# Late bands split between two tiles' rows, maxima three groups ahead and two heads at a time, rows in one transfer, fused code bits

### What does this kernel compute?

```
xn = layernorm(x)
q = (xn @ Wq) in 32 heads of 16;  k, v = xn @ Wkv, one head of 16 shared by all
scores = q k^T / 4 + slope_h * (kpos - qpos), causal
attention = softmax(scores) v @ Wo
idx[o, i] = sum over p < 4 of ((qweight[p, o, i // 32] >> (i % 32)) & 1) << p
y_l = xn @ lut4[o, idx[o, i]]^T      (y_h, of 8 bits, where |xn| > 64) + bias
x = x + attention + y
```

### What was edited?

Queue order, distance, pairs, and fewer bit instructions.

- SP sends the rows of tile 0, 14 of the late placements (n = 4, 5), the rows of tile 1, the other 14 (n = 6, 7), the rows of tile 2, and then Wo. ACT splits Wo at the end of tile 2 instead of tile 1.
- `MORE = 3`: the maxima run three groups ahead, so 12 heads of tile 1 stand ahead of the first scores (8 before), and the turn and split of tile t+1's maxima come in group (t, 5).
- Where there are four slots (tiles up to 3), DVE reduces two heads with one instruction, `pair_max`; it waits for both and frees both. Tiles beyond keep one head at a time. In the group of the split DVE reduces heads 0 and 1 first, then normalises, splits, and reduces 2 and 3.
- `mrows` is 96 partitions x 128, and the three rows go in one DMA of 24 KB.
- Shift and mask of the bit planes are one `scalar_tensor_tensor` for each k (four in all, not chained, group 1); shift and join are one for each of three levels (chained, group 2). The codes are taken in groups 3 and 5, and the cast to `idx` is POOL's, ahead of its code steps.

```diff
-        mrows = sb("mrows", [H0, 3, P], BF16)
+        mrows = sb("mrows", [3 * H0, P], BF16)
-        MORE = 2
+        MORE = 3
             def load_wo():
-                sp.wait_ge(idx_ready, 1)
+                sp.wait_ge(idx_made, 2)
                 sp.dma_start(woraw, a["wo0"].rearrange("(c p) n -> p c n", p=P)).then_inc(wo_in, 16)
             for t in range(ST):
                 sp.wait_ge(m_split, 3 * t + 3)
                 if t:
-                    sp.wait_ge(m_rows, 48 * t)
-                for i in range(3):
-                    sp.dma_start(qstack[K_ROWS + i:K_ROWS + i + 1, :, t * P:(t + 1) * P], mrows[:, i, :]).then_inc(m_rows, 16)
-                if t == 0:
-                    for n in range(QT, NQ):
+                    sp.wait_ge(m_rows, 16 * t)
+                sp.dma_start(qstack[K_ROWS:K_ROWS + 3, :, t * P:(t + 1) * P], mrows[:]).then_inc(m_rows, 16)
+                if t < 2:
+                    for n in range(QT + 2 * t, QT + 2 * t + 2):
                         place_q(n)
+                elif t == 2:
                     load_wo()
...
-                if t == 1:
+                if t == 2:
                     act.wait_ge(wo_in, 16)
...
-            def shift_planes():
+            def mask_planes():
...
                 for k in range(4):
-                    bit_op(nc.vector.tensor_scalar(shifted[:, :, k, :], planes, k, None, ALU.logical_shift_right))
+                    bit_count.inc(nc.vector.scalar_tensor_tensor(out=shifted[:, :, k, :], in0=planes, scalar=k, in1=ones,
+                                                                 op0=ALU.logical_shift_right, op1=ALU.bitwise_and))
...
                 for level in range(1, 4):
-                    bit_op(nc.vector.tensor_scalar(shifted[:, level, :, :], shifted[:, level, :, :], level, None, ALU.logical_shift_left))
-                bit_op(nc.vector.tensor_tensor(shifted[:, 0:2, :, :], shifted[:, 0:2, :, :], shifted[:, 2:4, :, :], ALU.bitwise_or))
-                bit_op(nc.vector.tensor_tensor(shifted[:, 0, :, :], shifted[:, 0, :, :], shifted[:, 1, :, :], ALU.bitwise_or))
+                    bit_op(nc.vector.scalar_tensor_tensor(out=shifted[:, 0, :, :], in0=shifted[:, level, :, :], scalar=level,
+                                                          in1=shifted[:, 0, :, :], op0=ALU.logical_shift_left, op1=ALU.bitwise_or))
...
+            def pair_max(t, h, j):
+                dve.wait_ge(m_filled, h + (t * H0 + 2))
+                width = (t + 1) * P
+                nc.vector.tensor_reduce(negm[:, t % 2, bass.ds(h, 2)], ps[:, j:j + 2, 0:width], AX.X, ALU.max, negate=True).then_inc(m_free, 2)
             def maxima(t, hg, js=range(4)):
-                for j in js:
-                    head_max(t, hg * 4 + j, j)
+                if m_slots(t) == 4:
+                    for j in js[0::2]:
+                        pair_max(t, hg * 4 + j, j)
+                else:
+                    for j in js:
+                        head_max(t, hg * 4 + j, j)
...
-                first = (0,) if turns_maxima(t, hg) else range(4)
+                first = (0, 1) if turns_maxima(t, hg) else range(4)
...
-            pool.wait_ge(idx_ready, 1)
+            for half in range(2):
+                pool.wait_ge(codes_taken, half + 1)
+                nc.gpsimd.tensor_copy(idx[:].rearrange("p (w j) -> p w j", j=32)[:, :, 16 * half:16 * half + 16], taken).then_inc(idx_made, 1)
+            pool.wait_ge(idx_made, 2)
```

More of the change, by code:

```diff
@@ L217, in layer0 @@
         bits = woraw.rearrange("p c n -> p (c n)").bitcast(I32)
+        shifted = bits[:, 0:16 * DT * WORDS].rearrange("p (l k w) -> p l k w", l=4, k=4)
+        taken = bits[:, 16 * DT * WORDS:32 * DT * WORDS].rearrange("p (w j) -> p w j", j=16)
         norm = Norm(nc, ctx, keep, "l0_", xn, bank)
@@ L276, in layer0 @@
         acc_copied, acc_turned, norm_step, head_done = (sem(n) for n in ("acc_copied", "acc_turned", "norm_step", "head_done"))
-        bit_step, idx_ready, hot_made, wl_step, waited = (sem(n) for n in ("bit_step", "idx_ready", "hot_made", "wl_step", "waited0"))
+        bit_step, codes_taken, idx_made, hot_made, wl_step, waited = (
+            sem(n) for n in ("bit_step", "codes_taken", "idx_made", "hot_made", "wl_step", "waited0"))
         wl_turned, wl_high, wl_low = sem("wl_turned"), sem("wl_high"), sem("wl_low")
@@ L502, in t_scores @@
                 if t and hg == 0 and kt == 0:
[L503 removed]
+                    pe.wait_ge(m_rows, 16 * (t + 1))
                 out = ps[:, score_bank(n, t), :].rearrange("p (h q) -> p h q", h=4)
@@ L575, in _ @@
                 m_scores(1, h, h % 4)
-            pe.wait_ge(m_rows, 48)
+            pe.wait_ge(m_rows, 16)
             t_scores(0, 0, 0)
@@ L857, in shift_planes @@
                 dve.wait_ge(esq_ready, ST)
+                dve.wait_ge(bit_step, bit_count.n)
                 planes = qw[:, 0:4, :, :].rearrange("p l c w -> p l (c w)")
+                ones = nibble[:, 0:1].unsqueeze(2).to_broadcast([P, 4, DT * WORDS])
                 for k in range(4):
-                    bit_op(nc.vector.tensor_scalar(shifted[:, :, k, :], planes, k, None, ALU.logical_shift_right))
-            def mask_planes():
-                flat = bits[:, 0:16 * DT * WORDS]
-                bit_op(nc.vector.tensor_tensor(flat, flat, nibble[:, 0:1].to_broadcast([P, 16 * DT * WORDS]), ALU.bitwise_and))
+                    bit_count.inc(nc.vector.scalar_tensor_tensor(out=shifted[:, :, k, :], in0=planes, scalar=k, in1=ones,
+                                                                 op0=ALU.logical_shift_right, op1=ALU.bitwise_and))
@@ L872, in take_codes @@
             def take_codes(half):
+                if half:
+                    dve.wait_ge(idx_made, half)
                 for i in range(4):
-                    bit_op(nc.vector.tensor_scalar(taken[:, :, 4 * i:4 * i + 4].rearrange("p w k -> p k w"), shifted[:, 0, :, :],
-                                                   4 * (4 * half + i), 15, ALU.logical_shift_right, ALU.bitwise_and))
-                bit_op(nc.vector.tensor_copy(idx[:].rearrange("p (w j) -> p w j", j=32)[:, :, 16 * half:16 * half + 16], taken))
+                    ins = nc.vector.tensor_scalar(taken[:, :, 4 * i:4 * i + 4].rearrange("p w k -> p k w"), shifted[:, 0, :, :],
+                                                  4 * (4 * half + i), 15, ALU.logical_shift_right, ALU.bitwise_and)
@@ L879, in code_steps @@
+                ins.then_inc(codes_taken, 1)
             def code_steps(hg):
                 if hg == 1:
-                    shift_planes()
+                    mask_planes()
                 elif hg == 2:
-                    mask_planes()
-                elif hg == 3:
                     join_planes()
[L887 to L890, removed]
+                elif hg in (3, 5):
+                    take_codes(hg // 4)
@@ L914, in split_max @@
                 if t:
[L915 removed]
+                    dve.wait_ge(m_rows, 16 * t)
                 src = ps[0:H0, TURNB, 0:P]
[L917 removed]
+                nc.vector.tensor_copy(mrows[0:H0, :], src).then_inc(m_split, 1)
                 dve.wait_ge(m_split, 3 * t + 1)
[L919 removed]
+                nc.vector.tensor_tensor(mrest, src, mrows[0:H0, :], ALU.subtract).then_inc(any_step, 1)
                 dve.wait_ge(any_step, 1 + t + (t > 0))
[L921 removed]
+                nc.vector.tensor_copy(mrows[H0:2 * H0, :], mrest).then_inc(m_split, 1)
                 dve.wait_ge(m_split, 3 * t + 2)
[L923 removed]
+                nc.vector.tensor_tensor(mrows[2 * H0:3 * H0, :], mrest, mrows[H0:2 * H0, :], ALU.subtract).then_inc(m_split, 1)
             def normalise(t, hg):
@@ L955, in group @@
                 if turns_maxima(t, hg):
-                    if beside:
-                        maxima(*beside, (1,))
                     split_max(t + 1)
```

5 lines of the change are left out of this document (2 added, 3 removed).

### What did one profiled run look like?

The page is one execution under the profiler, slowest core; times in us unless marked ns, Lnnn a source line. Parts: engine busy times, 40 slices in busy tenths (PEclk is TensorE's granted clock), DMA queues, the critical chain, the costliest instruction groups (busy, mean ns, idle before and its releaser), DMA issues. The chain is left out here.

```text
span 1784.4 us, 32078 instructions
## 1 busy us (share of the span) xinstructions
PE 1653.3 (93%) x10959; PEld 1276.0 (72%) x10959; DVE 1122.4 (63%) x1951; ACT 708.3 (40%) x1483; POOL 812.6 (46%) x806
## 2 busy tenths in 40 slices
PE   6767999999789999999999999999999999989999
PEld 4433444448568878878878878878878878867887
DVE  7867788604666676676576576576676676644333
ACT  4424556671135335325325325425325415432221
POOL 4089999100463363364364354355255264234331
PEclk9878999999899999999999999999999999989999
DMA  6540000000210000001001001001001002012101
GB/s 127 61 59 3 2 2 2 2 8 7 69 30 19 13 25 25 12 19 30 10 17 35 3 17 42 1 19 42 1 19 36 7 18 54 1 48 61 47 14 48
DMA packets 36417, 47.08 MB, mean 26 GB/s; under 512 B 12117, under 2 KB 18485, under 8 KB 36261
## 3 DMA queue, kind: packets, MB, share of 16 engines
q1 hardware_dynamic: 36282, 45.11, 10.6%
HBM read 37.56 MB, written 2.10 MB: 22 GB/s over the span
## 5 line engine op out<-in xcount | busy, mean ns | idle before, releaser
L1558 DVE TENSOR_TENSOR ptnl<-ps,ptnh 128x512 fp32r<-128x512 f32 (+1 forms) x320 | 203.8, 637 | 135.8 <-ACT ptnh L1476 130.1
L1476 ACT ACTIVATE ptnh<-ps 128x512 fp32r<-128x512 f32 (+1 forms) x320 | 177.6, 555 | 268.3 <-PE ps L1402 265.1
L71 PE MATMUL ps<-xth,wh 128*128 128x512 f32 (+1 forms) x560 | 225.5, 403 | 5.7 <-POOL wl L2019 4.1
L73 PE MATMUL ps<-xth,wl 128*128 128x512 f32 (+1 forms) x560 | 222.6, 398 | 0.0
L72 PE MATMUL ps<-xtl,wh 128*128 128x512 f32 (+1 forms) x560 | 222.4, 397 | 0.0
L904 DVE TENSOR_REDUCE negm<-ps 128x1 f32<-128x256 f32 (+12 forms) x224 | 178.2, 819 | 59.1 <-PE ps L473 51.3
L1546 DVE TENSOR_REDUCE negm<-ps 128x1 f32<-128x768 f32 (+3 forms) x224 | 183.4, 819 | 33.8 <-PE ps L1380 31.1
L71 PE MATMUL ps<-ptnh,vh 128*128 128x256 f32 x576 | 183.8, 319 | 10.3 <-DVE ptnl L1558 9.8
L715 ACT ACTIVATE pt<-ps 128x512 f32<-128x512 f32 x226 | 131.4, 597 | 91.8 <-PE ps L506 63.8
L73 PE MATMUL ps<-ptnh,vl 128*128 128x256 f32 x576 | 161.3, 280 | 0.0
L72 PE MATMUL ps<-ptnl,vh 128*128 128x256 f32 x576 | 160.7, 279 | 0.0
(11 more groups left out here) (227 smaller groups left out, 3838.8 us busy)
## 6 DMA issues: line engine op xcount, KB each, us to landing
raw<-in_w SPq DMA_DIRECT2D x48, 256.0 KB, 2.6
raw<-in_wo SPq DMA_DIRECT2D x32, 256.0 KB, 2.6
qstack<-qpart SPq DMA_DIRECT2D x40, 128.0 KB, 7.0
raw<-in_gate_main SPq DMA_DIRECT2D x10, 256.0 KB, 2.7
raw<-in_up_main SPq DMA_DIRECT2D x10, 256.0 KB, 2.8
raw<-in_down_main SPq DMA_DIRECT2D x10, 256.0 KB, 2.7
resid<-in_x SPq DMA_DIRECT2D x4, 512.0 KB, 5.4
out<-resid SPq DMA_DIRECT2D x8, 256.0 KB, 2.0
```

Source lines behind the costliest of these rows:

```text
L71: pe.matmul(out, lh, rh, start=first, stop=False)
L73: return pe.matmul(out, ll, rh, start=False, stop=last)
L1476: nc.scalar.activation(ptnh[:, i % PT_RING, 0:w], ps[:, b, 0:w], ACT.Copy).then_inc(high_ready, 1)
L1558: nc.vector.tensor_tensor(ptnl[:, i % PT_RING, 0:w], ps[:, b, 0:w], ptnh[:, i % PT_RING, 0:w].bitcast(F32), ALU.subtract).then_inc(low_rea ...
```

### How long did it take before?

| engine | busy us in the span | share |
|---|---|---|
| PE | 1653.3 | 93% |
| DVE | 1122.4 | 63% |
| POOL | 812.6 | 46% |
| ACT | 708.3 | 40% |

### Faster or slower?

The kernel now needs 0.97% less time.

After: 1767.65 us, the median of 4 runs (1763.18 to 1769.56), against 1783.95 for the kernel before in the same comparison. The ratio is 0.9903, 95% interval 0.9883 to 0.9923: 16.3 us less, where 20.6 were forecast (1762.9, range 1756 to 1771). The profiled execution took 1769.56 us, its span is 1767.8.

A forecast was written before the change was run, and what follows sets the result against it. PE, busy 93% of the span, was held to lose time waiting for the DMA of the maxima rows, 24.5 us in five waits. Gains 15.4 + 4.7 + 2.0 - 1.5 = 20.6 us off 1783.5 gave 1762.9, range 1756 to 1771.

The forecast's parts named there:

- Ahead of tile 0, and tile 0 to 1: Layer 0's attention: tile 1's scores start at 94.0 instead of 109.43, gain 15.4 us, including 1.15 ahead of tile 0.
- Rows in one DMA: Maxima rows sent as one 24 KB DMA: 3.1 us taken, what three 8 KB DMAs in a row need.
- Tile 1 to 2: Boundary of tiles 1 and 2: excess 4.2 us against 8.9, DVE late next with a 0.8 to 2.3 stall; gain 4.7.
- The shared port pair: DVE and GpSimd on SBUF: joins and masks could be held up by POOL's cast, but the sum stays the same.
- Pairs: Groups 0 to 4 of tile 2: the pair makes PE late by 0.3 to 0.4 us each; cost 1.5, 0 to 3.
- Tile 2 to 3: Boundary of tiles 2 and 3: the 1.09 us wait for rows and part of the low clock go; gain 2 us.
- Bit instructions: DVE in tile 0: integer instructions at 0.42 us each, masks 1.7 and joins 1.3; POOL's casts 1.5 to 3 each.
- Queue orders behind tile 1: Late placements n = 6, 7 and Wo, sent later, still arrive before they are needed; cost nothing.
- What follows attention: Everything after layer 0's attention depends on its end alone and shifts with it.
- the one that more comes back: Rival: split stalls go too and PE keeps full clock through tiles 0 to 3; 8 us more, 1755; chance 0.11.
- The slower one: Rival: pairs make PE and DVE run in turns in four-slot groups, deciding from 1.0 us a group; 1795; chance 0.04.

The follow-up runs named there:

- split_last: The changed kernel with DVE's split of the maxima behind heads 2 and 3 of its group instead of ahead of them; 1766.69 us, 0.9903.
- three_rows: The changed kernel with three DMAs of 8 KB for the maxima rows instead of one of 24 KB; 1769.87 us, 0.9920.
- norm_between: The changed kernel with normalise between the two pairs instead of behind them, where there are four slots; 1764.48 us, 0.9894.
- no_pairs: The changed kernel with one head per maximum instruction throughout; 1759.30 us, 0.9858.
- order_more: The kernel before with the new queue order and MORE = 3, keeping single maxima, three row DMAs and old bit instructions; 1765.93 us, 0.9892.
- old_bits: The changed kernel with the kernel before's shift, mask, join and cast on DVE in groups 1 to 5; 1774.02 us, 0.9948.

### Why was the prediction right, and where it was off?

The sign, the size and the mechanism held: the waits for the maxima rows were the cause, one part of them queue traffic and one part the short distance. The time came 4.8 us above the forecast, inside the range. One cost was put 6.5 us too low, and one gain, that of the bit instructions, too low as well; that the sum came so near is in part luck.

- **Ahead of tile 0, and tile 0 to 1: 15.4 us forecast, 16.5 measured** at tile 1's first scores, with 0.99 us of rest wait. The forecast start was 94.0, the measured one 92.93. That they agree to a microsecond is partly luck: split_last, the same up to its split, stands at 91.46. Two steps were loose in opposite ways. The first pair began at 68.39, 0.64 later than the first maximum before, and six took 4.02 us instead of 3.7, so tile 0 started at 71.62 and gained 0.3 of the 1.15 us; and the unchained masks took 1.4 us instead of 1.7, the chained joins 1.3 as forecast.
- **Rows in one DMA: 3.1 us taken, 3.25 measured**, and 3.26 with three DMAs. The Trainium skill, DMA: Bandwidth & Descriptors, in the section on why a DMA increments its semaphore by 16, would give this transfer three engines. A time can't show the engines, and the profile gives no landing for this transfer: 3.25 us from issue to scores is an upper bound for it, and next to 1.8 to 1.9 from issue to landing of 8 KB it neither bears the rule out nor speaks against it. It cost nothing against three in a row, and ahead of tile 0 it gained 0.9.
- **Tile 1 to 2: 4.7 us forecast, 3.9 measured** (20.4 at the ends of tile 1's last groups, 144.50 to 124.14, less 16.5). As forecast, DVE is late next, and its stall, 2.25 us, is at the top of the 0.8 to 2.3 given; without the hold-up by POOL it is 1.31 (three_rows).
- **The shared port pair** was said to change nothing, and the masks and joins met nothing. But at this boundary L928, a cast of 0.22 us elsewhere, takes 1.14 and ends with POOL's L1083 (117.13 and 117.04), where before it was L923 that took 1.38. The rule as the prediction gives it, for two SBUF inputs, covers L923 and not this cast; the Trainium skill, SBUF — State Buffer, Who interferes with whom, counts a cast, too, among the instructions that can contend with GpSimd. The 1.14 agrees.
- **Pairs: 1.5 us forecast, 8 measured.** This is the step that was off. The term counted only normalise behind the second pair in tile 2, and that part measured 0.53 us a group, 2.7 us in five (1.5, between 0 and 3, in the forecast). What it left out is that a pair also frees both slots late around the split. By the medians that is the larger part: norm_between, without the first, is still 5.2 us above no_pairs. Row by row less of it is shown: 0.5 us of the stall at the end of tile 1 (1.31 instead of 0.79), a wait of 0.99 to 1.43 us for the pair ahead of tile 2's turn, and a low clock in some profiles. The rest of the 8 us has no row. I had also credited the pair with shorter reductions, 0.62 against 0.68 in tile 0; in the run a pair of 256 takes 0.67 (4.02 / 6).
- **Tile 2 to 3: 2 us forecast**, not separable: with the pairs in the way tiles 2 and 3 ended 19.7 and 19.0 us earlier than before, less than the 20.4 ahead of them.
- **Bit instructions: some 3 us of DVE time forecast, 2.8 at tile 1's first scores, 6.4 in the medians.** Undersized too, on the other side; the likely reason, not shown, is that DVE work behind the split delays the next group's slots. POOL's casts took 1.04 us each, where 1.5 to 3 were given.
- **Queue orders behind tile 1: forecast at nothing.** Wo was issued at 118.29 without anyone waiting, and no wait for the rows of tile 2 is left.
- **What follows attention** was to shift with its end alone. In the profiles attention ended 20.7 us earlier, the 20.6 of the forecast, but what follows took 4.0 us more; against the second profile of the kernel before it ended 17.0 earlier, and what follows took the same. So 4 us of such a sum can't be told from scatter, and the 16.3 us of the medians are the better measure.

The rivals: the one that more comes back (1755) is nearly what the change does without its pairs, 1759.3. The slower one, PE and DVE in turns, exists in tile 2 in small: 0.53 us a group where 1.0 was its point of decision.

By the medians of the runs in turn (1783.95, 1777.15, 1765.93, 1759.30, 1767.65) the parts are: queue order 6.8 us, distance on top of it 11.2, bits and the one DMA 6.6, pairs -8.3. The third is the least certain: the intervals of order_more and no_pairs overlap (old_bits, a clean comparison, gives 6.4).

### What carries over to other kernels?

When a small transfer stands ahead of a stage, look both at what lies before it in its queue and at how much work lies between its source and its use: each of the two was worth 7 to 8 us alone and 19 together. Merging two reductions into one instruction saved nothing here (1.22 us against twice 0.62), and it hands both buffers back late; count what waits for the first half. Before a longer stall is put down to the edit, look for a kernel with the same edit and without the neighbour's hold-up: here two thirds of the difference was POOL's. And moving a stall is not removing it: three orders of the same split gave a wait for the slot, for the bank or for the rows.

### What did the runs show of the hardware?

- A reduction on DVE over 2 x 512 elements takes 1.22 us, two of 512 in a row 2 x 0.62: no fixed cost is saved that matters. At 2 x 256 it is 0.67 against 2 x 0.34.
- A PE stall of 2.25 us was followed by a stretch at a mean clock of 0.87 and one of 0.79 us by full clock, but one of 2.28 us (norm_between, 145.13) by full clock, too: the length of the stall alone doesn't tell.
- A step of DVE's split that takes 0.22 to 0.28 us took 1.14 to 1.38 where it began just behind an instruction of POOL, and ended with it; PE's stall was 2.13 to 2.25 us with that hold-up and 0.79 to 1.31 without.
- A `scalar_tensor_tensor` on 256 integers takes 0.42 us, as the two-input L870 before does, and four independent ones 1.43 us together. POOL casts 1024 integers to bf16 in 1.04 us.
- An edit of one stage's program came with 24 us in another stage: with 59 instead of 28 loads on the instruction queue, what follows attention took 1414 instead of 1390 us. The cause is inferred, as said above.
